# A graph-attention kernel: row numbers of compacted tables inside the merge, list scores ahead of the last reductions, x loaded ahead of the adjacency

### Which function is being tuned?

```python
x = _layernorm(x + gat(x, adj, kernel, attention_kernel, attention_kernel_2, bias))
x = _layernorm(x + (adj / clip(sum(adj, 2), 1)) @ x)

def gat(h, a, kernel, attention_kernel, attention_kernel_2, bias):
    feats   = jnp.einsum('bnf,hfo->bhno', h, kernel)
    f_self  = jnp.einsum('bnf,hfd->hbnd', h, attention_kernel)
    f_other = jnp.einsum('bnf,hfd->hbdn', h, attention_kernel_2)
    masked = a * jnp.einsum('hbnd,hbdm->hbnm', f_self, f_other)
    masked = jnp.where(masked >= 0, masked, 0.2 * masked) / 4 + jnp.where(a == 0, -1e9, 0)
    attn = softmax(masked) * (a != 0)
    return relu(attn @ feats + bias)     # heads side by side: 4 x 16 features
```

### What was edited?

Four moves. SyncE sends x of the graph after next ahead of its first four adjacency tiles, not behind the store of the outgoing graph. GpSimd starts the list gathers when their row numbers are there and puts the quarter's adjacency load behind the second of them; the quarters' gathers get a semaphore of their own. VectorE computes the row numbers of the lists (`list_rows`) between the merge's factors and its sums, and the quarter's (`quarter_rows`) between the sums and the residual. VectorE takes products and score sums of the 12 list slots ahead of the last reduction of the aggregation (`list_scores`), so that only the 5 quarter slots are left at the start of the next period; for this the aggregated messages lie in `sq` and no longer in `prod`.

```diff
@@ -27,7 +27,7 @@
 MEMBER = 2048.0
 
 STEPS_KEYS, STEPS_KINDS, STEPS_RANK, STEPS_Q, STEPS_ATTEND, STEPS_MERGE, STEPS_AGG = (
-    6, 14, 4, 5, 18, 19, 3)
+    6, 14, 4, 5, 21, 19, 3)
 STEPS_SPAN, STEPS_DRANK, STEPS_LONG, STEPS_LIST = (
     8, 6, 16, 2)
 
@@ -130,7 +130,6 @@
 
         sent_rest = prod[:, 0:2 * T * FW].rearrange("p (k t w) -> p k t w", k=2, t=T)
         sent_rest_upper = upper(sent_rest)
-        messages = prod[:, SN * F:SN * F + T * F].rearrange("p (t f) -> p t f", t=T)
         score = sb("score", [P, AS * HEADS])
         lrelu = sb("lrelu", [P, AS * HEADS])
         row_top = sb("row_top", [P, T * HEADS])
@@ -153,6 +152,7 @@
         work = sb("work", [P, 3, T, F])
         u, uc, sq = work[:, 0], work[:, 1], work[:, 2]
         from_list = sq
+        messages = sq
         stat = sb("stat", [P, 4, T])
 
         last_stat = sb("last_stat", [P, 5, T])
@@ -277,7 +277,7 @@
             sem("quarter_index_ready"))
         return_onehot_ready = sem("return_onehot_ready")
         slots_loaded = [sem(f"slots_loaded{p}") for p in range(2)]
-        lists_loaded = sem("lists_loaded")
+        lists_loaded, quarters_loaded = sem("lists_loaded"), sem("quarters_loaded")
 
         rows_step, attend_step, merge_step, agg_step = (
             sem("rows_step"), sem("attend_step"), sem("merge_step"), sem("agg_step"))
@@ -445,11 +445,11 @@
                     load_adj(next_b, range(4 + EARLY, T))
                 load_residual(b)
                 if after_next:
+                    load_x(after_next)
                     load_adj(after_next, range(4))
                 if b.j:
                     store_y(batches[b.j - 1])
                 if after_next:
-                    load_x(after_next)
                     write_table(after_next)
                     load_adj(after_next, range(4, 4 + EARLY))
 
@@ -536,16 +536,17 @@
                                slots_loaded[b.p])
 
             def gather_lists(b):
-                pool.wait_ge(quarter_load_ready, b.j + 1)
-                gather(quarter_adj[:, :], adj_quarters, quarter_load[:, 0:1], 4 * B * N - 1, quarter_loaded)
                 pool.wait_ge(list_index_ready, b.j + 1)
                 for s in range(GROUPS * GS + LS):
+                    if s == 2:
+                        pool.wait_ge(quarter_load_ready, b.j + 1)
+                        gather(quarter_adj[:, :], adj_quarters, quarter_load[:, 0:1], 4 * B * N - 1, quarter_loaded)
                     gather(gathered[b.p][:, SN + s, :], table[b.p], list_index[:, s:s + 1], N, lists_loaded)
 
             def gather_quarters(b):
                 pool.wait_ge(quarter_index_ready, b.j + 1)
                 for s in range(QS):
-                    gather(gathered[b.p][:, SL + s, :], table[b.p], quarter_index[:, s:s + 1], N, lists_loaded)
+                    gather(gathered[b.p][:, SL + s, :], table[b.p], quarter_index[:, s:s + 1], N, quarters_loaded)
 
             def dense(b):
 
@@ -1237,14 +1238,20 @@
                 s.after(a)
                 score_sums(0, SN)
 
-            def attend_lists(b):
+            def list_scores(b):
                 s = Steps(dve, attend_step, STEPS_ATTEND * b.j)
-                dve.wait_ge(lists_loaded, 16 * (GROUPS * GS + LS + QS) * (b.j + 1))
-                products(b, SN, SG, G0, L0)
-                products(b, SG, SL, L0, Q0)
+                dve.wait_ge(lists_loaded, 16 * (GROUPS * GS + LS) * (b.j + 1))
+                s(products(b, SN, SG, G0, L0))
+                a = s(products(b, SG, SL, L0, Q0))
+                s.after(a)
+                s(score_sums(SN, SL))
+                return s
+
+            def attend_lists(b, s):
+                dve.wait_ge(quarters_loaded, 16 * QS * (b.j + 1))
                 a = s(products(b, SL, AS, Q0, NT))
                 s.after(a)
-                a = s(score_sums(SN, AS))
+                a = s(score_sums(SL, AS))
                 s.after(a)
                 a = s(dve.tensor_tensor(per_head(score, 0, AS), per_head(score, 0, AS),
                                         penalty[b.p][:, :].unsqueeze(2).broadcast_to([P, AS, HEADS]), ALU.add))
@@ -1276,7 +1283,6 @@
                 dve.tensor_tensor(per_head(score, SL, AS), per_head(lrelu, SL, AS),
                                   shared_top[:, :].unsqueeze(1).broadcast_to([P, QS, HEADS]), ALU.subtract
                                   ).then_inc(exp_in_ready, 1)
-                return s
 
             def list_states(b, s):
                 dve.wait_ge(exp_ready, b.j + 1)
@@ -1325,7 +1331,13 @@
                                   ).then_inc(factor_in_ready, 1)
                 return s
 
-            def merge_sums(b, s, attend):
+            def scaled(out_, in_, k, t0, t1):
+                return dve.tensor_tensor(out_[:, t0:t1].rearrange("p t (h o) -> p t h o", h=HEADS),
+                                         in_.rearrange("p t (h o) -> p t h o", h=HEADS),
+                                         by_row(factor[:, k, :])[:, t0:t1].unsqueeze(3)
+                                         .broadcast_to([P, t1 - t0, HEADS, OUT]), ALU.mult)
+
+            def merge_factors(b, s, attend):
                 dve.wait_ge(factor_ready, b.j + 1)
                 attend.after(STEPS_ATTEND)
                 s(dve.tensor_tensor(den[:, 0, :], factor[:, 0, :], row_den[:, :], ALU.mult))
@@ -1339,20 +1351,17 @@
                 a = s(dve.tensor_tensor(factor[:, :, :], factor[:, :, :],
                                         den_sum[:, :].unsqueeze(1).broadcast_to([P, 2, T * HEADS]), ALU.mult))
                 s.after(a)
-
-                def scaled(out_, in_, k, t0, t1):
-                    return dve.tensor_tensor(out_[:, t0:t1].rearrange("p t (h o) -> p t h o", h=HEADS),
-                                             in_.rearrange("p t (h o) -> p t h o", h=HEADS),
-                                             by_row(factor[:, k, :])[:, t0:t1].unsqueeze(3)
-                                             .broadcast_to([P, t1 - t0, HEADS, OUT]), ALU.mult)
                 for half, (t0, t1) in enumerate(HALVES):
-                    a = s(scaled(from_list, returned[:, half, :, 0:F], 1, t0, t1))
+                    s(scaled(from_list, returned[:, half, :, 0:F], 1, t0, t1))
+
+            def merge_sums(b, s):
                 s(scaled(u, u, 0, 0, T))
-                s.after(a)
+                s.after(s.count)
                 dve.sem_inc(returned_read, 1)
-                s.after(s.count)
                 a = s(dve.tensor_tensor(u, u, from_list, ALU.add))
                 s.after(a)
+
+            def merge_residual(b, s):
                 dve.wait_ge(residual_loaded, 48 * (b.j + 1))
                 a = s(dve.scalar_tensor_tensor(u, u, 0.0, residual[b.p], ALU.max, ALU.add))
                 s.after(a)
@@ -1564,7 +1573,8 @@
 
             def period(b, next_b, after_next):
 
-                attend = attend_lists(b)
+                attend = attends[b.j]
+                attend_lists(b, attend)
                 if next_b:
                     take_keys(next_b, (3,))
                 list_states(b, attend)
@@ -1580,10 +1590,13 @@
                 merge = merge_tops(b)
                 if next_b:
                     ranks(next_b)
-                merge_sums(b, merge, attend)
+                merge_factors(b, merge, attend)
                 if next_b:
                     list_rows(next_b)
+                merge_sums(b, merge)
+                if next_b:
                     quarters = quarter_rows(next_b)
+                merge_residual(b, merge)
                 if next_b:
                     total(next_b)
                 normalise(b, merge)
@@ -1615,6 +1628,7 @@
                 aggregate(b, range(3, 5))
                 if after_next:
                     take_keys(after_next, (1,))
+                attends.append(list_scores(next_b))
                 aggregate(b, (5,))
                 if after_next:
                     take_keys(after_next, (2,))
@@ -1632,6 +1646,7 @@
             extract_quarters(batch0, quarters)
             row_scores(batch0)
             take_keys(batch1, (0, 1, 2))
+            attends = [list_scores(batch0)]
             pipeline(period)
```

### What does the profiler show before the change?

One profiled execution on the slowest core, in us unless ns is written; L12 is line 12 of the kernel. 1 busy time (PEld: TensorE's weight loads), 2 busy tenths in 40 slices (PEclk: granted clock), 3 DMA queues, 4 the chain that ended last, 5 costly groups with the idle time before them and its releaser, 6 DMA issues.

```text
span 617.4 us, 13626 instructions
## 1 busy us (share of the span) xinstructions
PE 422.8 (68%) x5170; PEld 397.8 (64%) x5170; DVE 423.0 (69%) x1142; ACT 304.3 (49%) x596; POOL 384.8 (62%) x365
## 2 busy tenths in 40 slices
PE   4965666589757895579767976599567977290253
PEld 4854655479646795569756876589557976280253
DVE  7117317975896549956896759935995579966655
ACT  2651533036683368436673467446853567313501
POOL 4177776767785657577775777577766777471000
PEclk9997967759986699679876898669965996686667
DMA  7894795948884796859784896669693993221101
GB/s 242 274 341 162 208 232 142 287 97 242 240 255 110 190 247 165 268 104 238 239 272 90 231 273 199 179 151 254 188 280 88 230 267 71 65 48 16 42 12 26
DMA packets 75653, 112.15 MB, mean 182 GB/s; under 512 B 45796, under 2 KB 57798, under 8 KB 75558
## 3 DMA queue, kind: packets, MB, share of 16 engines
q1 hardware_dynamic: 64550, 87.85, 43.8%
q0 software_dynamic: 11008, 23.05, 21.1%
HBM read 101.26 MB, written 9.61 MB: 180 GB/s over the span
## 4 chain that ended last, share of the span: by engine, by line
PE 38%; DVE 29%; DMA 11%; issue 6%; ACT 5%; SPq 5%; POOL 3%; POOLq 1%; ACTq 0%; DVEq 0%
PE mid L813 15%; PE mid L611 8%; PE ring L623 6%; PE mid L642 5%; SPq L398 4%; DMA adj_in<-in_adj_dram 4%; DMA x_in<-in_x_dram 3%; DVE prod L1224 3%; ACT work L931 3%; POOL gathered L525 3%; DMA gathered<-table,quarter_index 3%; DVE keys L1089 3%; PE mid L600 3%; DVE prod L1214 2%; DVE score L1220 2%
## 5 line engine op out<-in xcount | busy, mean ns | idle before, releaser
L525 POOL DMA_INDIRECT gathered<-table,index x192 | 222.6, 1159 | 93.4 <-issue 47.4
L889 ACT CAST adjT<-ring 128x1536 fp8e4<-128x1536 bf16 x96 | 134.1, 1406 | 89.4 <-PE ring L623 52.3
L813 PE MATMUL mid<-x_parts,adjT 128*128 128x192 bf16 (+3 forms) x1152 | 116.8, 262 | 24.4 <-DVE x_parts L1391 24.4
L813 PEld LDWEIGHTS mid<-x_parts,adjT 128*128 128x128 fp8e4 (+3 forms) x1152 | 107.5, 105 | 27.2 <-DVE x_parts L1391 24.7
L525 POOL DMA_INDIRECT gathered<-table,list_index x96 | 103.5, 1079 | 29.2 <-issue 28.3
L623 PE MATMUL ring<-ident_bf,adj_in 128*128 128x128 bf16 (+3 forms) x1152 | 89.5, 236 | 33.8 <-DMA adj_in<-in_adj_dram 21.9
L623 PEld LDWEIGHTS ring<-ident_bf,adj_in 128*128 128x128 bf16 (+3 forms) x1152 | 80.0, 110 | 40.6 <-DMA adj_in<-in_adj_dram 25.1
L642 PE MATMUL mid<-key_mat,adjT 128*128 128x128 f16 (+1 forms) x1248 | 93.1, 231 | 10.8 <-ACT adjT L889 9.9
L642 PEld LDWEIGHTS mid<-key_mat,adjT 128*128 128x128 fp8e4 (+1 forms) x1248 | 81.5, 104 | 14.2 <-issue 8.8
L1399 DVE TENSOR_REDUCE prod<-mid 128x128 f32<-128x384 f32 x48 | 26.7, 556 | 59.6 <-PE mid L813 59.3
L1089 DVE MAX8 keys<-mid 128x8 f32<-128x252 f32 x96 | 36.0, 416 | 45.5 <-PE mid L642 44.8
(11 more groups left out here) (209 smaller groups left out, 731.8 us busy)
## 6 DMA issues: line engine op xcount, KB each, us to landing
adj_in<-in_adj_dram SPq DMA_DIRECT2D x88, 750.0 KB, 8.7
table<-proj SPq DMA_DIRECT2D x8, 704.0 KB
adj_in<-in_adj_dram SPq DMA_DIRECT2D x8, 468.8 KB
gathered<-table,index POOLq DMA_INDIRECT x192
x_in<-in_x_dram SPq DMA_DIRECT2D x8, 352.0 KB
gathered<-in_x_dram SPq DMA_DIRECT2D x8, 352.0 KB
out_dram<-work SPq DMA_DIRECT2D x8, 352.0 KB
gathered<-table,list_index POOLq DMA_INDIRECT x96
```

The lines of the kernel that those rows point to most:

```text
L525: pool.indirect_dma_start(dst, None, src, bass.IndirectOffsetOnAxis(ap=index, axis=0), bounds_check=last, oob_is_err=False).then_inc(semap ...
L813: last = pe.matmul(mid[0:ROWS[t], g % 2, 256 * (t % 2):256 * (t % 2) + 3 * F], adjT[b.p][0:ROWS[c], c, P * t:P * t + ROWS[t]], x1_upper[0: ...
L889: act.copy(adjT[b.p][:, :, P * t:P * t + ROWS[t]], ring[:, t % 2, :, 0:ROWS[t]], saturate=False).then_inc(adjT_ready, 1)
```

### How fast was the old version?

| | before |
|---|---|
| median of 3 runs | 620.41 us (619.34 to 625.39) |
| the profiled execution: time, span | 619.12 us, 617.4 us |
| PE, DVE, ACT, POOL busy | 422.8, 423.0, 304.3, 384.8 us (68, 69, 49, 62%) |
| the chain that ended last | PE 38%, DVE 29%, DMA 11%, issue 6%, ACT 5%, SPq 5%, POOL 3% |
| DMA | 112.15 MB, mean 182 GB/s |
| 252 to 275 us: PE busy, granted clock, DMA share | 13.42 us, 0.66, 0.61 |
| 275 to 320 us | 36.44 us, 0.91, 0.87 |
| 320 to 342 us | 15.79 us, 0.59, 0.48 |
| 342 to 388 us | 35.74 us, 0.91, 0.87 |

### Faster or slower?

Run time went down by 4.5%.

The changed kernel takes 592.63 us (588.75 to 592.96, 4 runs) against 619.88 us: a ratio of 0.9547, 95% interval 0.9504 to 0.959. Its profiled execution took 592.36 us, with a span of 590.6 us.

A forecast was written before the change was run, and what follows sets the result against it. The prediction saw one batch's work around the merge as a single chain, held up by the late x and root. From 620.4 us it took 17 for early x and 11 for scores: 592 us, range 580 to 605.

The forecast's parts named there:

- The first step: Merge: x sent before adjacency loads cuts VectorE's 5.22 us root wait to about 1.4; 3.5 us in five periods, 17 us.
- a clock that stays up: TensorE, over the closed gap before the projection: if its clock stays up, the gain is greater; no size given.
- The second step: Scores: 12 of 17 slots move ahead of the last aggregation's reduction; 1.6 us in each of seven periods, 11 us.
- a danger to its sum: Merge: gathers fall behind, VectorE waits for forwarded rows, net loss 2 us per period, about 632 us; slower 0.05.
- little room: GpSimd works some 60 us per batch against a 66.5 us period becoming 61.5; gathers starting 3.5 us earlier only keep step.

### Why the prediction came out right, and where its sum did not

**What caused the outcome.** The early load of x. Alone in the old kernel it gave 591.95 us against 621.37; the whole change gave 592.63 against 619.88. It is enough by itself, but the other moves are not without worth: with x put back behind the store and the rest kept, the kernel took 601.55 us. With x early they add nothing to the time. In the old kernel SyncE sent for x only behind the store of the outgoing graph, TensorE waited 3.76 us for it before it could project, ScalarE's root (of the layernorm's variance) stood behind the copies of that projection, and VectorE waited 5.22 us for the root. With x sent ahead of the adjacency loads that last wait is 0.28 us, in the trace of the changed kernel and in that of the early x alone.

**The first step held, and its size was too small.** The prediction gave the early x 17 us (3.5 us in each of five graphs, with 1.4 us of VectorE's wait left over). Measured alone it is 29.4 us: in the traces the wait for the root, summed over the six middle graphs, fell from 25.9 to 3.2 us, and the stretch from the root to the end of the next aggregation by 4.9. For the wait the term was mis-sized because it moved the projection and left its length as it was, so that 1.4 us of the wait should have stayed. These are TensorE's stretches ahead of the projection and in it, the kernel before and then the changed one (the columns are the stretch, its length, the busy time and instructions of TensorE's matmuls and weight loads, VectorE, ScalarE and GpSimd, then TensorE's granted clock, the DMA share and GB/s):

```profile
325.70:329.50 3.80, 0.05 (x1) 0.00 (x0) 3.48 (x11) 0.22 (x1) 0.10 (x1) 0.74 0.64 123
329.50:340.00 10.50, 10.45 (x36) 9.44 (x36) 5.04 (x10) 5.48 (x11) 8.37 (x8) 0.50 0.25 58
```

```profile
307.00:313.20 6.20, 4.11 (x73) 3.89 (x73) 5.45 (x10) 3.97 (x12) 3.53 (x3) 0.72 0.82 275
313.58:319.10 5.52, 5.52 (x37) 5.07 (x36) 4.99 (x10) 4.45 (x8) 3.83 (x4) 1.00 0.19 38
```

After the 3.76 us of waiting, TensorE was granted half its clock, 1.2 GHz, through the whole projection; coming straight from the forwarded tables it was granted 2.4 GHz. The Trainium skill's "TensorE: Matmul & The Clock Gate", Part 1, says that the gate goes by how busy the engine has been of late; both stretches agree. Of the last six projections of the kernel before, five took 9.4 to 10.5 us and one 6.9; of those of the changed kernel five took 5.5 us and one 6.9. A wait does not settle the length alone: with x put back the projection took 7.1 to 7.2 us in five graphs after waits of 2.67 to 4.64 us, its transposes at half the clock and the rest mostly at the full one. The 4.9 us behind the root are not explained by this: with x put back that stretch stays at 155.5 us, as in the old kernel (155.4). The prediction named a clock that stays up as something that could add to the gain and left it out of the sum.

**The second step failed.** Moving the list slots' scores off the chain was to give 1.6 us in each of seven graphs, 11 us, on top of the first. The attention here is the stretch from the aggregation's end to the list results that are handed back to their rows, summed over the six middle graphs. With x late the price is right: it takes 82.8 us instead of 93.2, 1.7 us each. With x early it is not paid out: the attention takes 96.7 us with the scores moved and 96.9 us with them put back, and the time differs by 2.9 us with overlapping intervals. The stretch no longer ends with VectorE's work but with the last adjacency tiles, for which TensorE waits 14.4 us in five graphs, and 4.1 us with the scores put back. In one graph the tile waited for is there 32.0 us after the aggregation began, and after 31.6 us with the scores put back: the move lets TensorE ask sooner for a tile that comes no sooner. Only the last graph, without such loads, keeps the gain: it is 1.8 us longer with the scores put back. Why the tiles come late is shown in part. The loads sent at the aggregation's end took 6.3 to 9.3 us before and 8.6 to 11.9 us after the change. With half of GpSimd's row gathers left out TensorE's waits fall from 14.4 to 7.8 us, the attention from 96.7 to 83.9 us and the time to 584.02 us, so these gathers have a part in it. The Trainium skill's "DMA: Bandwidth & Descriptors", "Issuing engines are not separate DMA queues", says that transfers issued by GpSimd and SyncE run on the same 16 DMA engines and interleave; this agrees, though leaving gathers out also unloads GpSimd. Starting the loads earlier, by putting ScalarE's copies of the projection ahead of the root, gave as much time (583.05 us) and left 13.4 us of the waits. How the lateness divides between a full DMA, the start of the loads and the four tile buffers stays open.

**The row numbers in the merge.** The prediction put VectorE's wait for the forwarded tables at about 0.7 us and let it vanish in what was left of the wait for the root. It measured 0.61 us in one graph, but with x early there was nothing left for it to vanish in: the merge, from the tops to the variance, grew by 6.8 us over six graphs (98.2 against 91.4). This is the kind of loss that the prediction named as a danger to its sum, at 1.1 us a graph. With the row numbers back behind the residual the stretch is 92.5 us and the kernel takes 591.47 us, the same within the interval, since the first and last graph become 5.4 us longer.

**The two ends.** The prediction had no term for what earlier gathers are worth there. The first graph is 4.7 us shorter and the last 4.2. The last graph still gains 4.5 us with x put back and only 0.4 with the early x alone, so its gain belongs to the scores, rows and gathers: VectorE's wait for the quarters' gathers there was 2.87 us and is gone, and it is back at 2.06 us with the row numbers put back; putting the scores back costs this graph 1.8 us. The first graph's gain has no single owner: the graph takes 159.4 us before and 154.7 after the change, and 156.9, 158.1 and 159.6 us with the scores, the row numbers or x put back. The page's row for VectorE's products, before and after, with the wait for the quarters' gathers at its end, 11.66 us of it in the first graph before and 7.93 after:

```profile
L1214 DVE TENSOR_TENSOR prod<-gathered,proj 128x1536 f32<-128x1536 f32 (+3 forms) x32 | 25.4, 833 | 14.5 <-DMA gathered<-table,quarter_index 14.5
```

```profile
L1215 DVE TENSOR_TENSOR prod<-gathered,proj 128x1536 f32<-128x1536 f32 (+3 forms) x32 | 26.0, 834 | 8.7 <-DMA gathered<-table,quarter_index 7.9
```

So 592 us for 592.63 was partly luck: the early x was 12 us too small, and that nearly made up for the 11 us of scores, of which almost nothing was paid out. The parts do not add: 29.4 us for x alone, 19.8 us for the other parts alone, 27.2 us together.

**GpSimd.** The prediction saw little room there and let the earlier list gathers only keep it in step. That holds: the first list gather starts 8.8 us behind the tops, not 13.2 (4.4 us sooner, where 3.5 were expected), and GpSimd is 1% of the chain. Without the earlier start gathers do come late once the period is shorter: with the early x alone VectorE waits 2.90 us for the quarters' gathers in one middle graph, and with the row numbers back behind the residual 2.90 us in another. What the prediction did not ask is what the gathers do to the adjacency loads beside them.

### What carries over to other kernels?

Gains of several moves on one cyclic chain are not to be added: once one has closed a gap, price the others anew against the stretch that is then the longest, the transfers among them. When a wait ahead of TensorE goes, price the stretch behind it at both levels of the granted clock; here that was 10.45 against 5.52 us. A small load that gates a long chain goes into the queue ahead of big loads that are wanted later.

### What did the runs show of the hardware?

The same 36 fp32 matmuls of the projection took 10.45 us at a granted clock of 0.50 and 5.52 us at 1.00, the first behind 3.76 us of waiting and the second straight behind other matmuls. With x put back they took 7.18 us behind a wait of 2.67 us, the first part at the lower clock and the second mostly at the higher, so a wait alone does not tell the length. A 750 KB adjacency load sent at the aggregation's end took 11.31 us with a DMA share of 0.84 in the stretch behind it, where the loads sent at that point took 6.3 to 9.3 us in six graphs of the kernel before.
